# Staging the FFN weights: two buffers for W1 and its PSUM tile, all of W2 in one load, and the staging moved ahead of the FFN

## The diff under test

The load buffer of W1, and the PSUM tile of all transposes, get a second copy each. The W2 buffer grows to the whole matrix, which is loaded with eight DMAs that wait for nothing, and its 32 cache rows are made once all eight have landed. The staging is recorded between the mamba layer and the first FFN, not after the FFN's first layer norm, and the loads of f_w2 wait for the last two cache rows before the first of them, not each for its own row.

```diff
-            wnat = pb("p2_wnat", [128, 1, 1024], BF16)
-            wnatB = pb("p2_wnatB", [128, 8, 512], BF16)
+            wnat = pb("p2_wnat", [128, 2, 1024], BF16)
+            wnatB = pb("p2_wnatB", [128, 8, 4096], BF16)
             wstage = pb("p2_wstage", [128, 2, 1024], BF16)
-            p_tp = pps("p2_ptp", [128, 1024], BF16)
+            p_tp = pps("p2_ptp", [128, 2, 1024], BF16)
...
                 sl = ci % 2
-                if ci >= 1:
-                    te.wait(etp, et_toks[ci - 1])
+                if ci >= 2:
+                    te.wait(etp, et_toks[ci - 2])
                 tok = None
                 for k in range(8):
-                    tok = te.transpose(out=p_tp[:, k * 128:(k + 1) * 128],
+                    tok = te.transpose(out=p_tp[:, sl, k * 128:(k + 1) * 128],
...
             for i in range(32):
-                if i >= 1:
-                    gp.wait(ttp, tt_toks[i - 1])
-                gp.dma_start(out=wnat[:, 0, :],
-                             in_=h_W1[i * 128:(i + 1) * 128, :]).inc(ltpp[i % 2], 16)
+                sl = i % 2
+                if i >= 2:
+                    gp.wait(ttp, tt_toks[i - 2])
+                gp.dma_start(out=wnat[:, sl, :],
+                             in_=h_W1[i * 128:(i + 1) * 128, :]).inc(ltpp[sl], 16)
...
-            for quar in range(8):
-                gp.wait(ttp, tt_toks[ci - 1])
-                for k in range(8):
-                    gp.dma_start(out=wnatB[:, k, :],
-                                 in_=h_W2[k * 128:(k + 1) * 128,
-                                          quar * 512:(quar + 1) * 512]).inc(lnb, 16)
-                te.wait(lnb, lnb.n)
-                for j in range(4):
-                    prep_row(ci, [wnatB[:, k, j * 128:(j + 1) * 128] for k in range(8)],
-                             s_W2T[quar * 4 + j, :, :])
-                    ci += 1
-        return (wb_toks[0:32], wb_toks[32:64])
+            for k in range(8):
+                gp.dma_start(out=wnatB[:, k, :],
+                             in_=h_W2[k * 128:(k + 1) * 128, :]).inc(lnb, 16)
+            te.wait(lnb, lnb.n)
+            for j in range(32):
+                prep_row(ci, [wnatB[:, k, j * 128:(j + 1) * 128] for k in range(8)],
+                         s_W2T[j, :, :])
+                ci += 1
+        return (wb_toks[0:32], wb_toks[32:64], (ttp, ttp.n))
...
-            ptoks = prep_hook() if prep_hook is not None else None
+            ptoks = prep_toks
+            if ptoks is not None:
+                gp.wait(ptoks[2][0], ptoks[2][1])
+                gp.wait(ptoks[1][30][0], ptoks[1][30][1])
+                gp.wait(ptoks[1][31][0], ptoks[1][31][1])
             for k in range(32):
-                if ptoks is not None:
-                    gp.wait(ptoks[1][k][0], ptoks[1][k][1])
                 gp.dma_start(out=w2a[:, k, :], in_=s_W2T[k, :, :]).inc(l_w2, 16)
...
     emit_mamba()
+    p2toks = emit_prep2()
     if nsub >= 2:
-        emit_ffn("a", is_last=(nsub == 2), prep_hook=emit_prep2)
+        emit_ffn("a", is_last=(nsub == 2), prep_toks=p2toks)
```

More of the change, by code:

```diff
@@ L390, in prep_row @@
                     ac.wait(wtpp[sl], wb_toks[ci - 2][1])
-                ac.activation(out=wstage[:, sl, :], in_=p_tp[:, :],
+                ac.activation(out=wstage[:, sl, :], in_=p_tp[:, sl, :],
                               func=AF.Copy).inc(etp, 1)
@@ L399, in emit_prep2 @@
             for i in range(32):
-                if i >= 1:
-                    gp.wait(ttp, tt_toks[i - 1])
-                gp.dma_start(out=wnat[:, 0, :],
-                             in_=h_W1[i * 128:(i + 1) * 128, :]).inc(ltpp[i % 2], 16)
-                te.wait(ltpp[i % 2])
-                prep_row(ci, [wnat[:, 0, k * 128:(k + 1) * 128] for k in range(8)],
+                sl = i % 2
[3 more added lines that the diff above has]
+                             in_=h_W1[i * 128:(i + 1) * 128, :]).inc(ltpp[sl], 16)
+                te.wait(ltpp[sl])
+                prep_row(ci, [wnat[:, sl, k * 128:(k + 1) * 128] for k in range(8)],
                          s_W1T[i, :, :])
                 ci += 1
-            for quar in range(8):
-                gp.wait(ttp, tt_toks[ci - 1])
-                for k in range(8):
-                    gp.dma_start(out=wnatB[:, k, :],
-                                 in_=h_W2[k * 128:(k + 1) * 128,
-                                          quar * 512:(quar + 1) * 512]).inc(lnb, 16)
-                te.wait(lnb, lnb.n)
-                for j in range(4):
-                    prep_row(ci, [wnatB[:, k, j * 128:(j + 1) * 128] for k in range(8)],
-                             s_W2T[quar * 4 + j, :, :])
-                    ci += 1
-        return (wb_toks[0:32], wb_toks[32:64])
+            for k in range(8):
[7 more added lines that the diff above has]
+        return (wb_toks[0:32], wb_toks[32:64], (ttp, ttp.n))
     def emit_ln(xsrc, tiles, xn_fm, kind, lnps_bf):
@@ L831, in emit_mamba, with emit_ffn @@
             barrier(st)
-    def emit_ffn(tag, is_last, prep_hook=None):
+    def emit_ffn(tag, is_last, prep_toks=None):
         THF = T // 4
@@ L1183, in build_program @@
     emit_mamba()
+    p2toks = emit_prep2()
     if nsub >= 2:
-        emit_ffn("a", is_last=(nsub == 2), prep_hook=emit_prep2)
-    else:
-        emit_prep2()
+        emit_ffn("a", is_last=(nsub == 2), prep_toks=p2toks)
     if nsub >= 3:
```

## The computation

```python
x = x + mamba(layernorm(x))         # W_in, conv, scan, W_out
x = x + ffn(layernorm(x), W1, W2)   # W1 is (4096, 1024), W2 is (1024, 4096), both f32 inputs
x = x + block_attention(layernorm(x))
x = x + ffn(layernorm(x), W1, W2)   # the same weights again
# ffn: h = gelu(x @ W1.T + scale*(low-rank part of x) + b1)
#      out = h @ W2.T + scale*(low-rank part of h) + b2
```

## Where the time went without the edit

| | before |
|---|---|
| device time, median of 2 runs | 5772.91 us (5747.3 and 5798.52) |
| profiled execution, its own time | 5798.52 us |
| span of its slowest core | 5797.0 us |
| TensorE matmul busy | 2768.3 us (48%) |
| VectorE busy | 2549.2 us (44%) |
| ScalarE busy | 1756.3 us (30%) |
| GpSimd busy | 462.7 us (8%) |
| DMA, mean over the span | 60 GB/s |

### Its profile

The page is one execution under the profiler, slowest core; times in us unless marked ns, Lnnn a source line. Parts: engine busy times, 40 slices in busy tenths (PEclk is TensorE's granted clock), DMA queues, the critical chain, the costliest instruction groups (busy, mean ns, idle before and its releaser), DMA issues.

```text
span 5797.0 us, 41560 instructions; the slowest of 8 cores (5744.7 to 5797.0 us)
## 1 busy us (share of the span) xinstructions
PE 2768.3 (48%) x12765; PEld 1209.4 (21%) x12960; DVE 2549.2 (44%) x2198; ACT 1756.3 (30%) x2562; POOL 462.7 (8%) x498
## 2 busy tenths in 40 slices
PE   3352333313333233322222312688896444588898
PEld 3220111101111011101000111233333222233333
DVE  0007999169992599945999200011101333111100
ACT  2214555035551255522555011211211222211210
POOL 1130111001110011100000001200000000100000
PEclk9985676757666666766666655788997666788877
DMA  7422000410003200032000345522224111422221
GB/s 119 97 40 38 21 19 18 80 50 20 19 18 59 72 19 20 20 41 71 14 14 11 104 83 101 146 75 77 88 73 92 61 59 62 136 72 72 88 66 48
DMA packets 206270, 345.41 MB, mean 60 GB/s; under 512 B 50820, under 2 KB 96004, under 8 KB 206052
## 3 DMA queue, kind: packets, MB, share of 16 engines
q1 hardware_dynamic: 164774, 272.69, 17.1%
q0 software_dynamic: 41280, 70.05, 6.8%
HBM read 301.06 MB, written 71.45 MB: 64 GB/s over the span
## 4 chain that ended last, share of the span: by engine, by line
PE 33%; DVE 27%; issue 11%; DMA 11%; DVEq 7%; ACT 5%; SPq 4%; POOL 2%; ACTq 0%; another core or an unknown queue 0%; POOLq 0%
DVE m_hall L57 15%; PE f_pAb L57 11%; PE f_pAa L57 10%; DVEq L73 7%; DVE m_dBall L57 5%; SPq L57 4%; PE a_pA L57 3%; PE m_pB L57 3%; DMA p_wnat<-W 2%; DVE m_txd L57 2%; DMA m_yfr<-s_yfc 2%; DMA xres<-x 1%; PE p_ptp L57 1%; PE m_pA L57 1%; POOL m_diag L57 1%
## 5 line engine op out<-in xcount | busy, mean ns | idle before, releaser
L57 DVE TENSOR_TENSOR_SCAN m_hall<-m_dA,carry,m_dBall 128x512 bf16<-128x512 f32 x1024 | 1342.7, 1385 | 11.9 <-issue 11.0
L57 PE MATMUL m_pB<-m_gall,eye 128*128 128x512 bf16 x1018 | 362.2, 533 | 1434.4 <-DVE m_gall L57 1433.6
L57 ACT ACTIVATE m_dA<-m_delta,A_fm 128x512 f32<-128x512 f32 x1024 | 731.9, 721 | 949.8 <-DVE m_hall L57 854.1
L57 DVE BATCH_NORM_STATS2 stat<-xres 128x6 f32<-128x512 f32 x128 | 82.0, 682 | 1183.0 <-DMA xres<-s_x 963.1
L57 PEld LDWEIGHTS m_pB<-m_gall,eye 128*128 128x128 bf16 x1024 | 127.0, 129 | 1658.0 <-issue 1627.9
L57 ACT ACT_TABLE_LOAD x158 | 202.7, 1283 | 805.8 <-DVE r1a L57 380.9
L57 DVE TENSOR_TENSOR xres<-xres,b_bc 128x1024 f32<-128x1024 f32 x32 | 39.2, 1226 | 787.7 <-PE f_pAb L57 415.0
L57 POOL TENSOR_TENSOR m_diag<-convw_fm,eye 128x1920 bf16<-128x1920 f32 x64 | 239.3, 3739 | 1421.2 <-PE m_pB L57 1360.8
L57 DVE TENSOR_TENSOR m_dBall<-m_dxb,m_bcB 128x8192 bf16<-128x8192 bf16 x64 | 283.2, 4425 | 5.9
L57 DVE TENSOR_TENSOR m_gall<-m_hall,m_bcC 128x8192 bf16<-128x8192 bf16 x64 | 283.2, 4425 | 0.6 <-issue 0.6
L57 PE MATMUL f_pAb<-f_xnb,f_w1b 128*128 128x512 bf16 x996 | 276.2, 423 | 13.3 <-DMA f_w1b<-s_W1T 11.4
(11 more groups left out here) (155 smaller groups left out, 3414.8 us busy)
## 6 DMA issues: line engine op xcount, KB each, us to landing
xres<-s_x SPq DMA_DIRECT2D x96, 512.0 KB, 3.3
f_w1a<-s_W1T SPq DMA_DIRECT2D x128, 256.0 KB, 2.7
f_w1b<-s_W1T SPq DMA_DIRECT2D x128, 256.0 KB, 2.7
s_x<-xres SPq DMA_DIRECT2D x48, 512.0 KB
xres<-x SPq DMA_DIRECT2D x32, 512.0 KB, 3.7
m_wz<-s_WinT POOLq DMA_DIRECT2D x64, 256.0 KB, 3.0
m_wzz<-s_WinT SPq DMA_DIRECT2D x64, 256.0 KB, 2.8
m_wouta<-s_WoutT SPq DMA_DIRECT2D x64, 256.0 KB, 2.7
```

What stands on the lines that cost most here:

```text
L57: box["i"] = getattr(e, fname)(*a, **kw)
```

## On the chip

The edit saved 2.4% of the run time.

The changed kernel takes 0.976 times the time of the kernel before, with a 95% interval from 0.971 to 0.981: 2.4% faster, or 138 us of about 5750 (1 - 0.976 = 0.024, times 5750). The interval reaches down to 1.9%, so whether the gain is over 2% is not settled. In some runs cores of one die were granted a lower clock and took longer, and the ratios of whole times leave those runs out. Stretches of a trace are compared as medians over the eight cores; in the transposes of the staging the granted clock was 0.50 to 0.55 on every core of every trace here. The profiled execution took 5620.85 us, with a span of 5619.0 us on core 6; the profile before was taken on core 0.

What follows compares the result with a forecast made beforehand. The prediction took the staging to lie wholly on the path, since nothing else can run between the mamba barrier and the FFN. Gains of 92 + 53 - 10, about 135 us, gave 5640 us, range 5600 to 5695.

Steps and rivals of the forecast that it cites:

- a ring of load, transposes and next load: W1 half of the staging: two buffers cut a 6.3 us step to 3.3, 32 rows from 197 to about 105 us.
- W2, load of 62 to 65 us and rows of 1.7 us: W2 half of the staging: one load, then 32 rows in 54 us; about 115 us instead of 168, gaining about 53.
- The new place costs 10 us: Around the staging: about 5 us for lost overlap with the layer norm, some 5 for f_w2 loads competing with the norm's.
- 5 were forecast: Layer norm after the staging: some 5 us more, as f_w2's loads, bunched at the end, compete with the norm's loads.
- The 5 for standing one after the other: Layer norm and first weight load, overlapped before, now run in sequence: about 5 us more.
- The way to be slower: Staging: W1 gains nothing, the undivided W2 load takes 150 us, kernel about 5820 us; slower by over 2%: 0.04.
- The sum: Whole kernel: 92 for W1 plus 53 for W2 less 10 given back, a gain of about 135 us.

## Afterwards

### Why the prediction was right

The main cause is the second load buffer for W1. Alone, in the kernel before, it cut the W1 part from 195.4 to 103.7 us and the kernel to 0.983 of its time (97 us). Taken out of the changed kernel alone, it put the W1 part back to 194.5 us. The rest is the W2 part, 160.8 us before and 102.5 after, from one load in place of eight groups and the second PSUM tile.

- **W1, a ring of load, transposes and next load, halved to 3.3 us a row, worth 92 us.** Right: 3.4 us a row and 91.2 us. The ring is a little above half, as a load lands in 4.7 us with two in flight and in 4.4 alone. Undoing the second PSUM tile left W1 at 104.5 us, so the tile has no part in it.
- **W2, load of 62 to 65 us and rows of 1.7 us, worth 53 us.** The mechanism was right, and the sum a little low: a row took 1.67 us (51.7 us over 31 steps), the copy of a second pair waits for a store, as forecast, and the gain was 58.3 us. Both ends of the sum were too high: 168 us before were read on one core, where the median over the cores is 160.8, and 115 after were 102.5. The load was the mis-sized term: 55.9 us. It had been doubled from a 31 us load of another matrix, W_out, and that one had two more loads in flight beside it (rows below the list). The prediction did not split the 53 us. Undone singly, the second PSUM tile costs 21.1 us and the one load 22.0; undone together, 50.3. Most of the last 8 us came from something the prediction did not name: in the kernel before, 28 loads of the FFN's second weight, each waiting only for its own row, left during the last W2 group, whose loads took 15.7 us to their first transposes, where a last group without them took 11.3.
- **The new place costs 10 us.** Around the two parts 15.7 us of the gain were given back. The layer norm grew from 22.3 to 28.2 us beside the weight loads, 5.9 where 5 were forecast. The 5 for standing one after the other were mis-sized: about 9 us. The first load, now exposed, took 4.2 us; 2.9 us pass between the last transposes and the norm's first load; and about 2 us of the norm used to be hidden beside the staging, its 22.3 less the 20.4 us from the first weight load to the first transposes. Medians of these pieces leave under 1 us of the 15.7 open. Against this stand the 6.6 us in the W2 part: of two kernels with eight groups, one PSUM tile and two W1 buffers, the one with the new place and the new wait of the FFN's weight loads takes 9.3 us longer in all. So the 10 us were near as a net figure, made up otherwise than forecast.
- **The way to be slower: two converting loads in flight go no faster than one.** It did not come about. In the W1 part the DMA engines were busy for 0.46 of the time before and 0.81 after; there was room for the second load. The undivided W2 load took 55.9 us, not 150.
- **The sum.** 135 us forecast, 138 measured by the ratio, 133.8 from the traces. The two misses, 5 us too little for W2 and 6 too little given back, cancelled, and that the sum came out so close is luck. The 5640 us were counted from 5773, a median of two runs of which the slower took 5798.52; counted from 5750 the same sum gives 5615, and 0.976 of 5750 is 5612.

The rows of the W_out load (kernel before, core 0, window 150 to 185; size and median us to landing):

```profile
wnatB<-Wout POOLq DMA_DIRECT2D x8, 512.0 KB, 18.0
wxnat<-Wxm POOLq DMA_DIRECT2D x1, 384.0 KB, 28.6
wdtnat<-Wdt POOLq DMA_DIRECT2D x1, 256.0 KB, 29.7
```

By an estimate that leaves to W_out its share of the bytes (4096 of 4736 KB), twice its 31 us is 54 us, near the 55.9 measured; no run shows that this is the reason.

The clock played no part in the staging: it was granted at 0.50, the lower level of 1.2 GHz, before, and 0.50 to 0.53 after, and a row's transposes took 1.0 us in both, but for a few rows after the change of 0.6 to 0.8 us.

### What to carry to other kernels

When a repeated step is load, use, next load, one more buffer lets two steps share one landing time. The DMA busy share of the stretch, 0.46 here before the change, was a fair sign that a second load would find room. Before two improvements of one stage are added up, look for what each already hides: here one load without groups and a second PSUM tile cost 22 and 21 us when undone singly, 50 together. Where a bulk load nobody waits for yet is moved in time, look at what runs beside it in both places: here the last weight group took about 7 us longer with it, and the layer norm 6 us longer.

### What the runs showed of the hardware

A converting load (f32 in DRAM to bf16 in SBUF) keeps the DMA engines as busy as a plain load at about half the figure in the GB/s column. The windows view of the changed kernel, core 6, shows it in three stretches: the layer norm beside the f_w2 loads, the W2 load, and the W1 part (columns: window, length, busy us of PE, PEld, DVE, ACT and POOL, then PE clock, DMA busy share, GB/s).

```profile
3513.70:3543.60 29.90, 4.05 (x33) 3.13 (x34) 10.77 (x29) 5.97 (x9) 17.37 (x32) 0.50 0.96 303
3408.30:3459.40 51.10, 0.02 (x1) 0.05 (x2) 0.00 (x0) 1.02 (x1) 0.00 (x0) 0.50 0.99 167
3303.50:3408.30 104.80, 32.37 (x256) 24.75 (x256) 0.00 (x0) 31.74 (x31) 20.17 (x38) 0.50 0.81 155
```

With nearly all engines busy, the converting W2 load shows 167 GB/s and the plain loads 303. W2 is 8.4 MB as it lands and 16.8 MB as it is read, which over 55.9 us is 300 GB/s read. The column seems to count bytes as they land, so for a converting load the busy share is the one to read.
